# Ten of 25 weighted one-hot column tiles made on GpSimd in a graph-network kernel

**Profile.** One profiled execution on the slowest core, in us unless ns is written; L12 is line 12 of the kernel. 1 busy time (PEld: TensorE's weight loads), 2 busy tenths in 40 slices (PEclk: granted clock), 3 DMA queues, 4 the chain that ended last, 5 costly groups with the idle time before them and its releaser, 6 DMA issues.

```text
span 314.4 us, 5515 instructions
## 1 busy us (share of the span) xinstructions
PE 287.8 (92%) x2124; PEld 225.9 (72%) x2124; DVE 231.1 (74%) x477; ACT 142.1 (45%) x250; POOL 14.6 (5%) x33
## 2 busy tenths in 40 slices
PE   0889988999999899999998999999996999999993
PEld 0868756777778465578686888888884788878882
DVE  4899999988889689827841599998777435436775
ACT  0554333323333451332222449896585268553432
POOL 6072000000000000001000000000000000000000
PEclk9999999999999999999999999999999799999999
DMA  7960003395567956399948800000000450001222
GB/s 214 373 209 24 0 0 60 41 124 87 105 116 127 125 135 133 69 141 149 92 101 192 320 2 0 1 0 3 0 0 0 146 190 0 2 0 67 70 101 92
DMA packets 43945, 28.37 MB, mean 90 GB/s; under 512 B 34644, under 2 KB 36079, under 8 KB 43919
## 3 DMA queue, kind: packets, MB, share of 16 engines
q1 hardware_dynamic: 42095, 26.45, 39.4%
q10 hardware_dynamic: 1344, 1.18, 1.3%
q0 software_dynamic: 480, 0.39, 0.6%
HBM read 19.20 MB, written 8.81 MB: 89 GB/s over the span
## 4 chain that ended last, share of the span: by engine, by line
PE 60%; DVE 26%; ACT 5%; DMA 4%; issue 4%; SPq 0%; DVEq 0%; ACTq 0%
PE bank L769 11%; PE bank L844 9%; PE bank L867 8%; PE bank L704 6%; PE bank L602 5%; PE bank L619 4%; DVE hot_space L1266 3%; DVE hot_space L1262 2%; PE bank L803 2%; DVE x_t_lo L1192 2%; DVE xn L1155 2%; DMA adj_space<-adjacency 2%; DVE stats L1149 2%; PE bank L691 2%; DMA adjacency<-stage 2%
## 5 line engine op out<-in xcount | busy, mean ns | idle before, releaser
L878 ACT COPY stage<-bank 125x500 f32<-125x500 f32 x25 | 14.4, 576 | 56.1 <-PE bank L602 56.1
L602 PEld LDWEIGHTS bank<-hot_space 128*128 128x128 bf16 x750 | 21.2, 96 | 13.2 <-issue 13.1
L602 PE MATMUL bank<-hot_space 128*128 128x50 bf16 x750 | 23.0, 183 | 4.6 <-DVE hot_space L1266 4.6
L769 PE MATMUL bank<-sup_hi,a_hi 128*128 128x512 f32 x60 | 23.9, 398 | 0.0
L769 PE MATMUL bank<-sup_hi,a_lo 128*128 128x512 f32 x60 | 23.4, 391 | 0.0
L769 PE MATMUL bank<-sup_lo,a_hi 128*128 128x512 f32 x60 | 23.4, 390 | 0.0
L1266 DVE TENSOR_TENSOR hot_space<-hot_space,wgt_b 128x1500 bf16<-128x1500 bf16 x25 | 23.3, 934 | 0.0
L1262 DVE TENSOR_TENSOR hot_space<-key_h,iota_h 128x1280 bf16<-128x1280 f16 x25 | 20.5, 819 | 0.0
L704 PE MATMUL bank<-xn,x_space 128*128 128x512 f32 x40 | 18.8, 605 | 0.1
L691 PE MATMUL bank<-sup_hi,rows_hi 128*128 128x512 f32 x40 | 16.3, 408 | 1.2 <-DVE rows_lo L1374 1.2
L1561 DVE TENSOR_TENSOR hid_lo<-hid,hid_hi 128x512 fp32r<-128x512 f32 (+1 forms) x12 | 7.2, 603 | 13.8 <-ACT hid_hi L1093 13.7
(11 more groups left out here) (264 smaller groups left out, 699.5 us busy)
## 6 DMA issues: line engine op xcount, KB each, us to landing
adj_space<-adjacency SPq DMA_DIRECT2D x9, 625.0 KB, 7.4
adjacency<-stage SPq DMA_DIRECT2D x25, 218.8 KB
x_sb<-in_x SPq DMA_DIRECT2D x10, 256.0 KB, 8.4
out_y<-x_a SPq DMA_DIRECT2D x7, 256.0 KB
w_in_t<-in_w_in_turned ACTq DMA_DIRECT2D x1, 1024.0 KB, 8.3
adj_space<-in_L_gnn_weight SPq DMA_DIRECT2D x4, 256.0 KB, 8.0
adj_space<-in_L_mix_W_out SPq DMA_DIRECT2D x1, 1024.0 KB, 8.4
w_in_sb<-in_L_mix_W_in SPq DMA_DIRECT2D x1, 1024.0 KB, 7.0
```

Of the source, the lines that this page charges most:

```text
L602: last = mm(pt(("adj", g))[:, SPAN * i:SPAN * (i + 1)], hot_row[:, g % RING, i], hot_col[:, g % RING, k, i], start=(k == 0), stop=(k == 2))
L769: mm(pt(("out", m))[:], a[:, k, :], sup[:, k, :], start=(k == 0 and i == 0), stop=False)
L878: cp(out_ap, in_ap).then_inc(drained[turn[use][0]], 1)
```

**Starting point.**

| what | us |
|---|---|
| time, median of 3 runs (318.56 to 318.9) | 318.75 |
| the profiled execution: its own time | 316.09 |
| its span, first to last instruction | 314.4 |
| TensorE (PE) busy | 287.8 (92%) |
| VectorE (DVE) busy | 231.1 (74%) |
| ScalarE (ACT) busy | 142.1 (45%) |
| GpSimd (POOL) busy | 14.6 (5%) |

**Task.**

```python
support = jnp.matmul(layernorm(x), weight)
messages = support[src] * edge_weight[:, None]
gnn = jax.ops.segment_sum(messages, dst, num_segments=1250) + bias
x = x + gnn + mix(layernorm(x))
x = x + ffn(layernorm(x))          # attention pool, gates, 2 of 8 experts
```

**Modification.** For lots 1, 3, 5, ... 19 the multiplication that makes `hot_col` moves from VectorE's program to GpSimd's, as the same operation on the same tiles. It is placed behind GpSimd's gathers of the edge windows and ahead of its later fills, and waits for the lot's `hot_place`. The one semaphore that told TensorE that a lot is ready becomes three: the row tile, the columns by VectorE, and the columns by GpSimd. GpSimd's products also wait once for the weight parts.

```diff
--- before.py
+++ after.py
@@ -273,6 +273,9 @@
 
             return range(sum(SLOTS[:k]), sum(SLOTS[:k + 1]))
 
+
+        POOL_LOTS = list(range(1, 20, 2))
+
         g_idx = [sb(f"g_idx{i}", [1, 8], U32) for i in range(1)][0]
 
         scores = sb("scores", [P, T])
@@ -508,6 +511,14 @@
                                             in_=table.rearrange("(e o) -> e o", o=1),
                                             in_offset=bass.IndirectOffsetOnAxis(ap=start_u[0:GR, i:i + 1], axis=0)
                                             ).then_inc(S("window_w" if table is edge_weight else "window_in"), 16)
+            pool.wait_ge(S("wgt_parts"), 1)
+            for g in POOL_LOTS:
+                pool.wait_ge(S("hot_place"), g + 1)
+                nc.gpsimd.tensor_tensor(hot_col[:, g % RING].rearrange("p k q (n two) -> p k q n two", two=2),
+                                        hot_place[:, g % 2].rearrange("p q (n two) -> p q n two", two=2).unsqueeze(1)
+                                        .to_broadcast([P, 3, Q, SPAN // 2, 2]),
+                                        wgt_b[:, g].unsqueeze(3).to_broadcast([P, 3, Q, SPAN // 2, 2]), ALU.mult
+                                        ).then_inc(S("hot_cols_pool"), 1)
             for m in range(C):
                 wait_filled(pool, ("w_vo", m))
             pool.wait_ge(S("rows_done"), 3)
@@ -596,7 +607,11 @@
 
                 for g in lots:
                     wait_free(pe, ("adj", g))
-                    pe.wait_ge(S("hot_ready"), g + 1)
+                    pe.wait_ge(S("hot_row"), g + 1)
+                    if g in POOL_LOTS:
+                        pe.wait_ge(S("hot_cols_pool"), POOL_LOTS.index(g) + 1)
+                    else:
+                        pe.wait_ge(S("hot_cols"), g + 1 - sum(n <= g for n in POOL_LOTS))
                     for i in range(Q):
                         for k in range(3):
                             last = mm(pt(("adj", g))[:, SPAN * i:SPAN * (i + 1)], hot_row[:, g % RING, i],
@@ -1238,6 +1253,7 @@
                 wait_drained(v, "weights")
                 link(nc.vector.tensor_copy(wgt_b[:, :, 1], twice(rest)))
                 link(tt(wgt_b[:, :, 2], twice(rest), wgt_b[:, :, 1], ALU.subtract))
+                v.sem_inc(S("wgt_parts"), 1)
 
             def count_missing():
                 wait_filled(v, "covered")
@@ -1261,13 +1277,15 @@
                        ).then_inc(S("hot_place"), 1)
                     tt(hot_row[:, slot].rearrange("p q (n two) -> p q n two", two=2),
                        key_h[:, tiles].unsqueeze(2).to_broadcast([P, Q, P // 2, 2]),
-                       key_pairs.unsqueeze(1).to_broadcast([P, Q, P // 2, 2]), ALU.is_equal)
+                       key_pairs.unsqueeze(1).to_broadcast([P, Q, P // 2, 2]), ALU.is_equal).then_inc(S("hot_row"), 1)
+                    if g in POOL_LOTS:
+                        continue
                     v.wait_ge(S("hot_place"), g + 1)
                     tt(hot_col[:, slot].rearrange("p k q (n two) -> p k q n two", two=2),
                        hot_place[:, g % 2].rearrange("p q (n two) -> p q n two", two=2).unsqueeze(1)
                        .to_broadcast([P, 3, Q, SPAN // 2, 2]),
                        wgt_b[:, g].unsqueeze(3).to_broadcast([P, 3, Q, SPAN // 2, 2]), ALU.mult
-                       ).then_inc(S("hot_ready"), 1)
+                       ).then_inc(S("hot_cols"), 1)
 
             def softmax_q(t):
```

**Outcome.** The kernel now needs 3.8% more time.

| | before | after |
|---|---|---|
| time, median of 4 runs each, us | 318.65 | 330.63 |
| ratio, 95% interval | | 1.038 (1.032 to 1.044) |
| profiled execution, its own time, us | 316.09 | 328.71 |
| its span, us | 314.4 | 326.5 |

A forecast was written before the change was run, and what follows sets the result against it. The prediction took the chain through VectorE's work on six pairs of lots as the bound there, and TensorE in 113 to 141 us. Sum: 318.75 + 12.3 (turns) + 1 (late lot 19) = 332 us, range 321 to 346.

The forecast's parts named there:

- GpSimd's product and VectorE's operations on two tiles take turns: In six pairs, GpSimd starts when the odd row tile is done and VectorE's even lot waits for it: 12.3 us.
- The rival that VectorE is not held up and only GpSimd's lateness counts: In the pairs, GpSimd runs from 58.5 to 61.4 without turns; TensorE loses some 0.5 us a pair, 322 us; chance 0.25.
- GpSimd's product at 2.9 us: Length of one 1500-element product, top of 1.5 to 2.9 us from a fill and a select, starting at 59.15.
- 2.05 us a pair: VectorE's even lot starts 2.9 us later instead of 0.85 us later in each of six pairs, 12.3 us in all.
- 1 us for lot 19's columns coming late: In 113 to 141 us TensorE is busy 27.88 of 28 us, so lot 19's lateness costs its full length: 1 us.
- The two terms above: The sum's two additions: 12.3 us for turns in six pairs and 1 us for a late lot 19.
- the best case at 315 us: GpSimd at the fill's 1.5 us without turns: six periods each shrink by TensorE's idle 0.58 us; faster had chance 0.07.
- the 3.5 us of the forecast: The best case's gain in the six pairs: the 0.58 us that TensorE idles in 9 us, six times.

**Why the prediction was right, and which of its terms were off.**

The forecast was 332 us, slower, and 330.63 was measured. The main cause is the one that the sum was built on: when GpSimd multiplies two tiles in SBUF, VectorE's next operation on two tiles stands still until it is done. In each of six pairs of lots (1 and 2 to 11 and 12, between 49 and 100 us before) VectorE loses 2.51 us (its comparison takes 2.93 us in place of 0.42) to save a product of 0.85 us, which is 1.66 us net and 10.0 us in six, on a stretch where VectorE is on the chain. The pairs show just that: the four in which TensorE's granted clock was 0.99 or 1.00 took 1.64 to 1.67 us longer than before.

- **That GpSimd's product and VectorE's operations on two tiles take turns.** Right, and shown. With six of the products added on GpSimd for no reader and nothing taken from VectorE the kernel took 336.67 us against 317.41, a ratio of 1.058 (1.048 to 1.068), and VectorE's operation behind the row tile took 3.44 us in place of 0.93. With GpSimd filling the columns with a constant in place of multiplying, which reads nothing, the same comparison was back at 0.41 us and the time at 322.21 us (four runs, 317.72 to 324.44). The Trainium skill, "SBUF — State Buffer", section "SBUF: two separate sides", calls the port pair that VectorE and GpSimd share an exclusive lock, held for a whole instruction, and lists VectorE's operations with two SBUF inputs as in its way only against a GpSimd operation that reads SBUF. The traces agree on both sides: 2.93 us against the product, 0.41 us against the fill.
- **The rival that VectorE is not held up and only GpSimd's lateness counts (322 us).** Wrong as an account of this kernel: products that no one read cost 19 us, and with fills of 2.76 us in their place, for which TensorE did wait, the six pairs took only 0.98 us more than before.
- **GpSimd's product at 2.9 us, begun when VectorE's odd row tile is done.** The start fits the forecast; the length, worked out from a select of 0.49 us for 250 elements, is too long: started with VectorE idle it took 2.70 us. In the pairs it ended 2.57 us behind VectorE's row tile (64.22 against 61.65 us) and held VectorE up by 2.51 us. The sum had 2.05 us a pair and 12.3 in six; at the full clock it was 1.65 and 9.9. The Trainium skill, "GPSIMD Engine Reference", section "Elementwise — side-by-side cycle accounting", measures about 2.6 cycles an element for an operation on two float32 tiles (its case is an addition); at the page's 1.2 GHz that is an estimate of 3.25 us for 1500 elements. This bfloat16 product took 2.70 us, and the measurement decides.
- **1 us for lot 19's columns coming late, where TensorE has no slack.** It did not come: the stretch with lots 14 to 24 takes 47.4 us in both kernels, and with only lots 15, 17 and 19 on GpSimd the ratio was 0.9975 (0.9925 to 1.0025).
- **What the sum did not have: TensorE's clock.** In two of the six pairs of the changed kernel's profile TensorE, having waited, ran on at the lower of its two levels, 1.2 GHz, and these two took 2.59 and 2.43 us longer than before where the other four took 1.64 to 1.67. So about 1.7 of the 11.65 us that the six pairs lost in this profile is the clock's. In another execution, of the changed kernel with two more GpSimd products behind the lots, the clock was 1.00 in all six and they lost 9.9 us. The two terms above were 3.4 us too large together, and the clock, which the sum did not have, made up for half of that: that the total came within 1.4 us is in part luck.
- **What was to be gained.** The forecast put the best case at 315 us. With nine of the odd lots weighted by no engine at all the kernel took 316.21 us against 317.41, 0.6% less (0.1 to 1.0%). In its profile the six pairs were 3.7 us shorter, near the 3.5 us of the forecast, but the time fell by only 1.2 us. Even a free helper could have brought little, since TensorE is busy for 46.5 of the 50.7 us in which the pairs lie.

**What to carry to other kernels.**

Moving an operation on two SBUF tiles from VectorE to GpSimd does not take it off VectorE's program where VectorE goes on with operations on two SBUF tiles: it puts GpSimd's longer time there (2.51 us for 0.85 here). It is harmless where VectorE has slack (lots 15, 17 and 19 cost nothing), and GpSimd work that reads nothing does not hold VectorE up in this way (0.41 us for the same comparison beside a fill). Before moving work, price what the best outcome is worth by leaving the work out: here 0.6%.

**What the runs showed of the hardware beyond what was expected.**

Not all of VectorE's work is shut out. Of two operations inside one GpSimd product (112.06 to 115.28 us) in the timeline of the changed kernel, the one that takes an operand from a PSUM bank keeps its usual 0.69 us, and the one with two SBUF tiles takes 0.75 in place of 0.42 and ends 0.28 us behind the product:

```profile
113.52 0.69 DVE L1304 TENSOR_TENSOR sup_lo<-bank,sup_hi 128x512 fp32r<-128x512 f32 x1 [0.80 <-ACT sup_hi L973]
...
114.81 0.75 DVE L1312 TENSOR_TENSOR q_buf<-q_buf,q_red 128x256 f32<-128x256 f32 x1
```

A reduction of 4.61 us with one input ran through another product at its usual length (4.55 before). Nor does GpSimd always come next: in lot 17 VectorE's `rows_lo` got in ahead of it, kept its 0.69 us, and GpSimd's record grew from 3.22 to 3.81 us, by about as much. It ended 2.55 us behind `rows_lo`, as it ended 2.57 us behind the row tile in the pairs:

```profile
136.99 0.82 DVE L1278 TENSOR_TENSOR hot_space<-key_h,iota_h 128x1280 bf16<-128x1280 f16 x1
137.73 0.69 DVE L1392 TENSOR_TENSOR rows_lo<-adj_space,rows_hi 128x512 fp32r<-128x512 f32 x1
```

```profile
137.16 3.81 POOL L517 TENSOR_TENSOR hot_space<-hot_space,wgt_b 128x1500 bf16<-128x1500 bf16 x1 [4.95 <-DVE hot_space L1274]
```

What decides who goes first was not tried.

The lower clock came after TensorE had waited 2.27 us for GpSimd and, after one lot, 0.65 us for VectorE. Its instructions there:

```profile
52.98 0.92 PE L617 MATMUL bank<-hot_space 128*128 128x50 bf16 x30 [2.27 <-POOL hot_space L517]
53.74 0.46 PE L625 MATMUL bank<-ident,q_buf 128*128 128x128 f32 x2
54.84 1.41 PE L617 MATMUL bank<-hot_space 128*128 128x50 bf16 x30 [0.65 <-DVE hot_space L1284]
```

and the stretches of 1 us around them (the number behind the engines' busy times is the granted clock):

```profile
52.30:53.30 1.00, 0.32 (x13) 0.35 (x14) 1.00 (x2) 0.00 (x0) 0.54 (x1) 1.00 0.00 0
53.30:54.30 1.00, 0.89 (x26) 0.61 (x22) 1.00 (x2) 0.37 (x1) 0.00 (x0) 0.84 0.00 0
54.30:55.30 1.00, 0.46 (x12) 0.49 (x13) 0.96 (x3) 0.48 (x2) 0.00 (x0) 0.50 0.00 0
...
59.30:60.30 1.00, 1.00 (x4) 0.80 (x3) 0.96 (x4) 0.00 (x0) 0.00 (x0) 0.50 0.15 18
60.30:61.30 1.00, 1.00 (x5) 0.73 (x4) 1.00 (x3) 0.00 (x0) 0.30 (x1) 0.75 0.06 5
```

The granted clock was 0.50 of full speed, 1.2 GHz, from 54.3 to 60.3 us, and the lot's 30 products took 1.41 us in place of 0.92. In the same profile it was 0.50 again from 78 to 81 us, behind waits of 2.10 and 0.69 us for a pair of lots. In another execution, of the changed kernel with two more GpSimd products behind the lots, TensorE waited as long before the same pair at 74.39 and 76.25 us (2.08 and 0.69 us), and the clock stayed at 1.00; so these waits alone do not settle it, and what does stays open.
